# Two column tiles for the filter products, and work moved from ScalarE to VectorE, in an attention-and-filter kernel on eight cores

## The chip, the cores and the metric

One Trainium2 chip. The kernel runs on its 8 cores; each core takes one image batch entry (1 of 8) of `x` with all parameters, and nothing is exchanged between them. The metric is the time in microseconds on the device of the slowest core.

## What is computed

`x` is 8 x 512 x 128 x 128 in float32. Two layers are added to it one after the other, each behind a group normalisation over 32 groups of channels (`_gn`):

```
# layer 0: efficient attention, 8 heads of 64 channels, S = 128*128
A  = einsum('mi,bhis->bhms', Wa, xh) + ba
Bm = einsum('ni,bhis->bhns', Wb, xh) + bb
V  = einsum('ni,bhis->bhns', Wv, xh) + bv
G  = einsum('bhms,bhns->bhmn', A, softmax(Bm, -1))
Z  = einsum('bhmn,bhns->bhms', G, softmax(V, 2))
# layer 1: 12-tap filters, separable in rows and columns
y = upfirdn2d(x, up_filter, up=2, pad=(11,10,11,10), gain=4)
y = y + bias
y = clip(where(y >= 0, y, 0.2*y) * sqrt(2), -256, 256)
y = upfirdn2d(y, down_filter, down=2)
x = x + y
```

## The kernel before, in words

A core works through four units of 128 channels. A unit has an attention stage and a filter stage. Every engine's program is written out by hand with semaphores (`units` calls `attention(u)` and `filters(u, more)` on each engine), the loops are unrolled, and the order of an engine's work is the order of the lines. SP issues all loads, stores and the swaps below; it executes them in order too.

**Attention.** 32 blocks of four columns of the image (`NBLK`, `WB`). First pass (`attend_block`): scores, running maximum, exponential, transposes by TensorE, and `sum_block`, which multiplies 128 x 64 weights into either the lower or the upper 64 rows of PSUM (`m_ps[par][d, :]`). Second pass (`values`): per block `value` (fp32, 512 columns), `z`, `subtract_max`, `v_t`. `z(k, par)` is the second attention product: for each of the four columns one fp32 matmul with 128 x 128 weights `ev_` against `gaug` (128 x 130, both heads side by side, block diagonal, a column of ones for the sum in each). `norm_z` on VectorE inverts the sums and multiplies, `add_z` on GpSimd adds the result to `x`.

**Filters.** 16 batches (`NBAT`) of 8 images (`IMG`), an image being one channel's 128 x 128. Batch `g` is worked on while the rows of `g + 1` are prepared. For image `i` of a batch:

- `up_rows(g+1, i)` (TensorE, three fp16 matmuls with 266 columns into PSUM bank 6; the operands are split in a high and a low half: high x high, high x low, low x high), interleaved between those of `down_rows`.
- ScalarE copies bank 6 whole into `t1w[i % 2]` (`t1_whole`, L676, counted in `s_tw`) and as fp16 into `t1[..., 0, ...]` (`t1_high`, L680, counted in `s_th`). GpSimd subtracts the two into the low half (`t1_low`, L529, counted in `s_t1`). The next `up_rows` waits for `s_th`.
- `up_columns(g, i)` (TensorE, eight fp16 matmuls with 138 columns, `mm4`). For this the halves of `t1` must be swapped between the upper and lower 64 partitions: `swap_rows` on SP, three DMAs for each half batch of four images (L362 when four highs are done; L365 when that has landed and the four lows are done; L367). `up_columns` waits for them (`s_swt`) at `i == 0` and `i == 4` of the next batch.
- ScalarE adds the bias and bends (`yb`, L713), VectorE clips (`clip_image`, L286).
- `down_rows(g, i - 2)` (LAG of two images; four fp32 matmuls with 128 x 128 weights from `yb`, 64 or 69 columns), and for each pair of images six fp16 products with the remainder rows (`dr_2`). ScalarE and VectorE split the result in halves (`down_high` L695, `down_low` L1094).
- `down_columns` (fp16, 64 and 69 columns, six matmuls an image), `down_remainder`, `add_out` (VectorE, L1103), store.

An upsampled image has 266 columns and rows, 10 more than two tiles of 128. These 10 (`REM`) of the 8 images of a batch are worked on together as 80 rows (`RR`): `keep_rows`, `keep_columns`, `remainder_high`, `remainder_low` and `remainder_own` on GpSimd, `remainder_rows` and `remainder_columns` on TensorE.

**Normalisation for the filters.** Images of batch `j + 2` are normalised in float32 into `xn` (`norm` on ScalarE, L685, two halves a batch at images 0 and 4) and in fp16 into `xn_2` (`xn_high`, ScalarE, L690, images 2 and 6); GpSimd makes the low half (`norm_low`, L516) of both. Only one `xn` exists: `norm` waits for the GpSimd of the batch before (`s_xn`).

All matmuls go through `mm` (L1203), so their line is that of the helper; the tiles tell them apart. An fp32 matmul gives two records of MATMUL and two of LDWEIGHTS.

## Time and profile before

| | us |
|---|---|
| median of 3 runs | 1820.86 |
| lowest and highest | 1820.84, 1895.95 |
| profiled execution, time | 1821.46 |
| its span, slowest core (core 0) | 1819.7 |
| spans of the other cores | 1803.3 to 1818.7 |
| granted TensorE clock of the cores, share of full | 0.988 to 0.996 |

The span runs from the first to the last instruction of the profiled core; 1.8 us of the execution's time lie around it. The trace and the rows below are of core 0. PE is TensorE, PEld its weight loads, ACT ScalarE, DVE VectorE, POOL GpSimd.

### The profile page before, as it was taken

To read this page: it belongs to the slowest core of one execution; us is meant where nothing else is said; L and a number is where in the kernel's file an instruction comes from. 1 tells how busy PE (TensorE), PEld (TensorE's weight loads), DVE (VectorE), ACT (ScalarE), POOL (GpSimd) and SP (SyncE) were. 2 spreads that over 40 slices of the span, in tenths; PEclk is the share of its full clock that TensorE was granted. 3 is DMA by queue.
4 is the path that set the end of the run, shared out by engine and by line. 5 is a ranking of instruction groups with operands and counts; after the bars stand their busy time and mean duration, and the time that the engine had idled before them with its cause. 6 is when DMAs were issued, how large, how long until landed. Compare 5 with 4: busy or idle time off the path is not lost.

```text
span 1819.7 us, 53837 instructions; the slowest of 8 cores (1803.3 to 1819.7 us)
## 1 busy us (share of the span) xinstructions
PE 1663.5 (91%) x20800; PEld 1430.4 (79%) x20844; DVE 1263.3 (69%) x3092; ACT 1561.2 (86%) x3137; POOL 1245.0 (68%) x2155
## 2 busy tenths in 40 slices
PE   0699989999999989999999998999999998999998
PEld 0356689999956669999975667999996566899998
DVE  5796766666688676676679767766668967666654
ACT  0598889999888979999979897999988897999995
POOL 3256778888645768888845666878864566888884
PEclk9999999999999999999999999999999999999998
DMA  8500016555510004555540001555552000233332
GB/s 250 155 1 1 24 46 149 152 141 151 142 48 1 2 24 109 140 154 154 151 118 2 1 2 53 145 130 154 154 133 82 2 1 1 48 89 85 75 86 74
DMA packets 250930, 156.08 MB, mean 86 GB/s; under 512 B 10932, under 2 KB 242356, under 8 KB 250676
## 3 DMA queue, kind: packets, MB, share of 16 engines
q1 hardware_dynamic: 249280, 152.22, 32.2%
q8 instruction: 167, 2.74, 0.6%
q14 instruction: 87, 0.71, 0.2%
q10 hardware_dynamic: 1396, 0.41, 0.1%
HBM read 71.71 MB, written 33.55 MB: 58 GB/s over the span
## 4 chain that ended last, share of the span: by engine, by line
PE 60%; ACT 16%; DMA 7%; issue 6%; POOL 5%; SPq 4%; DVE 3%; POOLq 0%; DVEq 0%; ACTq 0%
PE ps L1203 56%; DMA p<-t 6%; PE ps L1258 4%; ACT t L636 3%; ACT yb L713 3%; ACT pt L676 2%; POOL t L529 2%; SPq L318 2%; ACT t L680 2%; ACT xb L641 2%; ACT tspr L645 1%; POOL t1r L535 1%; SPq L315 1%; ACT xn L690 1%; POOL xn L516 1%
## 5 line engine op out<-in xcount | busy, mean ns | idle before, releaser
L1203 PE MATMUL ps<-dn_t,yb 128*128 128x64 f32 (+1 forms) x4096 | 628.9, 257 | 0.0
L1203 PEld LDWEIGHTS ps<-dn_t,yb 128*128 128x128 f32 x4096 | 587.7, 192 | 1.9 <-issue 1.4
L1203 PE MATMUL ps<-up,xn 128*128 128x266 f16 x1536 | 409.5, 278 | 9.1 <-DVE xn L1083 5.8
L529 POOL TENSOR_TENSOR t<-pt,t 128x266 f16<-128x266 f32 x480 | 327.3, 682 | 125.7 <-ACT t L680 120.6
L713 ACT ACTIVATE yb<-ps,bias_b 128x532 f32<-128x532 f32 x512 | 363.3, 710 | 32.7 <-PE ps L1203 25.6
L286 DVE TENSOR_SCALAR yb<-yb 128x532 f32<-128x532 f32 x512 | 249.4, 487 | 162.2 <-ACT yb L713 160.8
L482 POOL TENSOR_TENSOR xh<-xh,pt 128x512 f32<-128x512 f32 x124 | 205.1, 1656 | 102.1 <-DVE pt L946 102.1
L1203 PE MATMUL ps<-up_a,t 128*128 128x138 f16 x1920 | 254.5, 223 | 17.1 <-DMA p<-t 16.8
L1203 PE MATMUL ps<-up_b,p 128*128 128x138 f16 x1920 | 254.3, 223 | 0.0
L472 POOL COPY xn<-xh 128x448 f32<-128x448 f32 x128 | 123.0, 961 | 189.7 <-PE ps L1203 134.1
L1203 PEld LDWEIGHTS ps<-up,xn 128*128 128x128 f16 x1536 | 221.8, 145 | 14.4 <-DVE xn L1083 6.9
L1094 DVE TENSOR_TENSOR z<-ps,z 128x512 f16<-128x512 f32 x256 | 175.6, 686 | 64.8 <-ACT z L695 59.2
L676 ACT ACTIVATE pt<-ps 128x266 f32<-128x266 f32 x480 | 189.7, 395 | 35.3 <-PE ps L1203 28.3
L680 ACT ACTIVATE t<-ps 128x266 f16<-128x266 f32 x512 | 198.2, 392 | 0.0
L1203 PEld LDWEIGHTS ps<-gaug,p 128*128 128x128 f32 x1024 | 133.2, 190 | 62.7 <-issue 40.6
L695 ACT ACTIVATE z<-ps 128x512 f16<-128x512 f32 x256 | 154.8, 605 | 16.1 <-PE ps L1203 16.1
L516 POOL TENSOR_TENSOR xn<-xn 128x256 f16<-128x256 f32 x240 | 165.3, 700 | 0.0
L1203 PEld LDWEIGHTS ps<-up_a,t 128*128 128x128 f16 x1920 | 143.2, 98 | 19.8 <-issue 17.5
L1203 PEld LDWEIGHTS ps<-up_b,p 128*128 128x128 f16 x1920 | 153.0, 97 | 0.0
L636 ACT ACTIVATE t<-xc,sc 128x512 f32<-128x512 f32 x128 | 150.0, 1172 | 0.0
L1203 PEld LDWEIGHTS ps<-xn,pt 128*64 128x64 f32 x2048 | 70.5, 138 | 98.6 <-issue 88.4
L493 POOL CAST yc<-yb 128x40 f16<-128x40 f32 x256 | 102.5, 400 | 61.4 <-DVE yb L286 61.4
(175 smaller groups left out, 3758.9 us busy)
## 6 DMA issues: line engine op xcount, KB each, us to landing
xc<-in_x SPq DMA_DIRECT2D x64, 512.0 KB, 5.3
xh<-in_x SPq DMA_DIRECT2D x60, 512.0 KB, 6.3
p<-t SPq DMA_DIRECT2D x240, 128.0 KB, 2.5
out<-xh SPq DMA_DIRECT2D x60, 512.0 KB, 3.9
t<-t SPq DMA_DIRECT2D x120, 128.0 KB, 2.5
xn<-in_x SPq DMA_DIRECT2D x8, 512.0 KB, 6.8
xh<-in_x SPq DMA_DIRECT2D x8, 256.0 KB, 4.0
out<-xh SPq DMA_DIRECT2D x8, 256.0 KB, 2.6
```

The source lines that it names most:

```text
L286: return nc.vector.tensor_scalar(v, v, CLAMP, -CLAMP, ALU.min, ALU.max)
L472: nc.gpsimd.tensor_copy(xhb[par][:, :, 0:P - LATE], xh_wc[:, bass.ts(k, WB), 0:P - LATE])
L482: nc.gpsimd.tensor_tensor(xv, xv, zs_[par][:].rearrange("p w h m -> p w (h m)"), ALU.add).then_inc(s_x1, 1)
L516: return nc.gpsimd.tensor_tensor(xn_2[:, par, 1, c, :], xn[:, c, :], xn_2[:, par, 0, c, :], ALU.subtract)
L529: nc.gpsimd.tensor_tensor(t1[:, par, 1, i, :], t1w[i % 2], t1[:, par, 0, i, :], ALU.subtract).then_inc(s_t1, 1)
L636: act.activation(xcb[r].rearrange("p (w h) -> p w h", w=WB), xc_wh[:, bass.ts(k, WB), :], ACT.Identity, bias=nm0).then_inc(s_xv, 1)
L676: act.activation(t1w[i % 2], ps[:, bank, 0:UP], ACT.Copy).then_inc(s_tw, 1)
L680: act.activation(t1[:, par, 0, i, :], ps[:, bank, 0:UP], ACT.Copy).then_inc(s_th, 1)
L695: act.activation(z1[:, p // 2, 0, p % 2 * 2:p % 2 * 2 + 2, :, :].rearrange("p r c h -> p (r c h)"), dz_ps[p % 2], ACT.Copy).then_inc(s_zh, 1)
L713: act.activation(yb[:, i % YRING, :, :], y_ps[i % 2], ACT.Prelu, alpha=SLOPE, bias=bias_b[:, bass.ds(c0 + i, 1)]).then_inc(s_y, 1)
L1094: nc.vector.tensor_tensor(lo, dz_ps[p % 2], hi, ALU.subtract).then_inc(s_z1, 1)
L1203: return nc.tensor.matmul(o, l, r, start=start, stop=stop, skip_group_check=share)
```

## The change

Four things.

1. Every matmul of the filter stage (with `means`, `keep_busy` and the averages) becomes two, each with 64 of the 128 weight columns and one half of the output's partitions (`mm2`). So that the remainder also has 128 rows, its 80 rows become 128 (`REMP = 16`), the added ones zero: set once at the start by three memsets on GpSimd.
2. `norm` of ScalarE goes to VectorE (`norm_next`), after the clips of images 0 and 4 (4 and 6 in a unit's first batch); `xn_high` stays on ScalarE at images 2 and 6 (5 and 7 in the first batch).
3. `t1_high` of odd images is made by VectorE from `t1w`, not by ScalarE from PSUM, behind `clip_image`, with a semaphore of its own (`s_tv`). `up_rows` of an even image then waits for the whole copy (`s_tw`) only.
4. `z` becomes 16 fp32 matmuls a block on four tiles of 64 x 64 (output half `q`, head `h`), without the zero blocks of `gaug`; the heads lie in two PSUM banks.

```diff
-RR = IMG * REM
+REMP = 16
+RR = IMG * REMP
...
-        z_ps = [ps[:, i:i + 2, :].rearrange("p b (w n) -> p (b w) n", w=2) for i in (2, 4)]
+        z_ps = [ps[:, i:i + 2, 0:WB * (HEAD + 1)].rearrange("p h (w n) -> p w h n", w=WB) for i in (2, 4)]
...
+        def even_highs(g, n):
+            unit, j = divmod(g, NBAT)
+            return unit * (IMG + (NBAT - 1) * HALF) + (IMG + (j - 1) * HALF + (n + 1) // 2 if j else n)
+
+        def odd_highs(g, n):
+            unit, j = divmod(g, NBAT)
+            return unit * (NBAT - 1) * HALF + (j - 1) * HALF + n // 2
...
@@ SP, batch
-                        sp.wait_ge(s_th, IMG * (g + 1) + HALF)
+                        sp.wait_ge(s_th, even_highs(g + 1, HALF))
+                        sp.wait_ge(s_tv, odd_highs(g + 1, HALF))
                         swap_rows(n, 1 - par, 0, 0)
...
@@ GpSimd
+            nc.gpsimd.memset(t1r[:], 0.0)
+            nc.gpsimd.memset(yc[:], 0.0)
+            nc.gpsimd.memset(yr[:], 0.0)
...
-                nc.gpsimd.tensor_tensor(yrb[:, par, :, :], v[:, 2 * P:UP].unsqueeze(2).to_broadcast([RR, REM, IMG]),
-                                        own[:].unsqueeze(1).to_broadcast([RR, REM, IMG]), ALU.mult).then_inc(s_yrc, 1)
+                nc.gpsimd.tensor_tensor(yrb[:, par, :, :], v[:, 2 * P:2 * P + REMP].unsqueeze(2).to_broadcast([RR, REMP, IMG]),
+                                        own[:].unsqueeze(1).to_broadcast([RR, REMP, IMG]), ALU.mult).then_inc(s_yrc, 1)
...
             def t1_low(u, g, i, par):
                 pool.wait_ge(s_tw, IMG * (g - u - 1) + i + 1)
-                pool.wait_ge(s_th, IMG * g + i + 1)
+                if i % 2:
+                    pool.wait_ge(s_tv, odd_highs(g, i + 1))
+                else:
+                    pool.wait_ge(s_th, even_highs(g, i + 1))
...
@@ ScalarE, batch
                             t1_whole(g + 1, i, 6)
-                            t1_high(g + 1, i, 1 - par, 6)
+                            if i % 2 == 0:
+                                t1_high(g + 1, i, 1 - par, 6)
...
-                        when = (4, 5, 6, 7) if first else (0, 2, 4, 6)
+                        when = (5, 7) if first else (2, 6)
...
-                            h, high = divmod(when.index(i), 2)
-                            if high:
-                                xn_high(j + 2, par, 1, h)
-                            else:
-                                norm(j + 2, 1, h)
+                            xn_high(j + 2, par, 1, when.index(i))
...
@@ VectorE
+                def norm_next(j, h):
+                    c = slice(h * HALF, (h + 1) * HALF)
+                    dve.wait_ge(s_xn, 2 * (NBAT * u + j - 1) + h + 1)
+                    nc.vector.tensor_scalar(xn[:, c, :], xh[:, bass.ds(j * IMG + h * HALF, HALF), :], r1[:, 1:2],
+                                            nmr1[:, 1:2], ALU.mult, ALU.add).then_inc(s_xs, 1)
...
+                def t1_high(g, i, par):
+                    dve.wait_ge(s_tw, IMG * (g - u - 1) + i + 1)
+                    nc.vector.tensor_copy(t1[:, par, 0, i, :], t1w[i % 2]).then_inc(s_tv, 1)
...
                         clip_image(g, i)
+                        if i % 2 and after(1):
+                            t1_high(g + 1, i, 1 - par)
+                        when = (4, 6) if first else (0, 4)
+                        if i in when and after(2):
+                            norm_next(j + 2, when.index(i))
...
@@ TensorE
+            def mm2(o, l, r, start):
+                for t in (slice(0, HEAD), slice(HEAD, P)):
+                    last = mm(o[t], l[:, t], r, start, True, share=True)
+                return last
+
             def mm3(o, lh, ll, rh, rl, first):
-                mm(o, lh, rh, first, True, share=True)
-                mm(o, lh, rl, False, True, share=True)
-                return mm(o, ll, rh, False, True, share=True)
+                mm2(o, lh, rh, first)
+                mm2(o, lh, rl, False)
+                return mm2(o, ll, rh, False)
...
                     for w in range(WB):
-                        last = mm(z_ps[par][:, w, 0:HPU * (HEAD + 1)], ev_[par][:, w * H:(w + 1) * H],
-                                  gaug[:].rearrange("p h m -> p (h m)"), True)
+                        for q, rows in enumerate(HALVES):
+                            for h, d in enumerate(HALVES):
+                                last = mm(z_ps[par][rows, w, h, :], ev_[par][d, w * H + q * HEAD:w * H + (q + 1) * HEAD],
+                                          gaug[d, h, :], w == 0, True, share=True)
...
@@ TensorE, up_rows
-                    pe.wait_ge(s_t1 if copied else s_th, IMG * g + i)
+                    if copied:
+                        pe.wait_ge(s_t1, IMG * g)
+                    elif i % 2:
+                        pe.wait_ge(s_th, even_highs(g, i))
+                    else:
+                        pe.wait_ge(s_tw, IMG * (g - u - 1) + i)
...
-                        mm(o[:, 0:DA], yb[:, i % YRING, 0, v], dn_t[:, DB - DA:DB], r == 0 and c == 0, True, share=True)
+                        mm2(o[:, 0:DA], yb[:, i % YRING, 0, v], dn_t[:, DB - DA:DB], r == 0 and c == 0)
```

In the same way `mm2` takes the place of `mm` in `mm4`, `keep_busy`, `means`, the averages, the rest of `down_rows` and of `up_rows`, and in `remainder_columns`.

## Rows read from the trace of the kernel before

**Rows 1.** The page, busy time, share of the span and instructions of each engine.

```profile
PE 1663.5 (91%) x20800; PEld 1430.4 (79%) x20844; DVE 1263.3 (69%) x3092; ACT 1561.2 (86%) x3137; POOL 1245.0 (68%) x2155
```

**Rows 2.** Windows of one batch: stretch, length, busy us (instructions) PE, PEld, DVE, ACT, POOL.

```profile
1700.00:1715.88 15.88, 15.60 (x244) 15.47 (x243) 8.88 (x23) 15.34 (x36) 13.47 (x27) 1.00 0.35 87
...
814.40:830.30 15.90, 15.63 (x245) 15.50 (x243) 12.15 (x24) 15.48 (x35) 13.56 (x28) 1.00 0.55 147
```

**Rows 3.** The page, chain that ended last, share of the span by line.

```profile
PE ps L1203 56%; DMA p<-t 6%; PE ps L1258 4%; ACT t L636 3%; ACT yb L713 3%; ACT pt L676 2%; POOL t L529 2%; SPq L318 2%; ACT t L680 2%; ACT xb L641 2%; ACT tspr L645 1%; POOL t1r L535 1%; SPq L315 1%; ACT xn L690 1%; POOL xn L516 1%
```

**Rows 4.** The tile `p`, which the swap writes: who waited for its DMA, landing.

```profile
  PE ps L1203: 16.8, 17
...
DMA to landing us min/median/max: 2.4/2.5/6.4
```

**Rows 5.** Timeline of PE, a batch of the last unit: start us, us, instructions.

```profile
1704.42 0.54 PE L1203 MATMUL ps<-dn,z 128*128 128x64 f16 x12
1704.80 0.28 PE L1203 MATMUL ps<-up_a,t 128*128 128x138 f16 x2
...
1705.29 0.38 PE L1203 MATMUL ps<-dn_t,yb 128*128 128x64 f32 x2
1705.51 0.28 PE L1203 MATMUL ps<-up,xn 128*128 128x266 f16 x1
1705.62 0.34 PE L1203 MATMUL ps<-dn_t,yb 128*128 128x69 f32 x2
1705.79 0.28 PE L1203 MATMUL ps<-up,xn 128*128 128x266 f16 x1
...
1710.07 0.30 PE L1203 MATMUL ps<-dr,xb 80*128 80x10 f16 x6
1710.23 0.28 PE L1203 MATMUL ps<-up_a,t 128*128 128x138 f16 x2
...
1714.31 0.40 PE L1203 MATMUL ps<-dn,yc 128*80 128x64 f16 x6
1714.54 0.28 PE L1203 MATMUL ps<-dn_rs,tspr 80*80 80x5 f32 x2
```

**Rows 6.** Timeline of PE in the first attention pass, round `sum_block`.

```profile
129.92 1.02 PE L1203 MATMUL ps<-t,wbs 128*128 128x512 f32 x2
130.87 0.69 PE L1203 MATMUL ps<-xn,pt 128*64 128x64 f32 x16
131.55 0.66 PE L1258 MATMUL ps<-ident,p 128*128 128x128 f32 x4
```

**Rows 7.** Timeline of ACT in the batch of rows 5.

```profile
1705.01 0.81 ACT L685 ACTIVATE xn<-xh,nmr,r 128x512 f32<-128x512 f32 x1
1705.72 0.70 ACT L713 ACTIVATE yb<-ps,bias_b 128x532 f32<-128x532 f32 x1
...
1706.67 0.39 ACT L680 ACTIVATE t<-ps 128x266 f16<-128x266 f32 x1
1706.94 0.60 ACT L695 ACTIVATE z<-ps 128x512 f16<-128x512 f32 x1
```

**Rows 8.** Lines of DVE by form: count | busy us, mean ns | idle before.

```profile
L286 DVE TENSOR_SCALAR yb<-yb 128x532 f32<-128x532 f32 x512 | 249.4, 487 | 162.2 <-ACT yb L713 160.8
...
L1076 DVE TENSOR_SCALAR xn<-xh,nm,r 128x512 f32<-128x512 f32 x8 | 4.4, 544 | 0.6 <-DVE nmr L1108 0.5
```

**Rows 9.** Timeline of SP, first half's swap in two batches.

```profile
782.19 0.60 SPq L362 DMA_DIRECT2D p<-t  x1
...
786.80 0.62 SPq L367 DMA_DIRECT2D p<-t  x1
...
1703.29 0.59 SPq L362 DMA_DIRECT2D p<-t  x1
```

**Rows 10.** Timeline of PE where the batch after the first of these begins.

```profile
789.41 0.28 PE L1203 MATMUL ps<-up_a,t 128*128 128x138 f16 x2 [0.29 <-DMA p<-t]
```

**Rows 11.** Timeline of PE in the second attention pass, `z` of one block.

```profile
622.20 1.06 PE L1203 MATMUL ps<-gaug,p 128*128 128x130 f32 x8
```

**Rows 12.** Timeline of ACT there, the exponential of the values.

```profile
621.05 0.69 ACT L654 ACTIVATE p<-ps,bv_col 128x512 f32<-128x512 f32 x1 [0.50 <-PE ps L1203]
```

More of the change, by code:

```diff
@@ L145, in attention_then_filters @@
         t1 = sb("t1", [P, 2, 2, IMG, UP], fp16)
[L146 removed]
+        t1r = sb("t1r", [P, 2, 2, REMP, IMG], fp16)
         yb = sb("yb", [P, YRING, 2, UP])
[L148 to L151 removed]
+        yc = sb("yc", [P, 2, 2, 2, REMP, IMG], fp16)
+        yr = sb("yr", [RR, 2, 2 * P + REMP])
+        yrb = (tspr[0][0:RR, :, :, :].rearrange("p w h m -> p (w h m)").bitcast(fp32)
+               .rearrange("p (t q i) -> p t q i", t=2, q=REMP))
         z1 = sb("z1", [P, 2, 2, HALF, 2, H], fp16)
@@ L244, in attention_then_filters @@
         s_th = sem("up_rows_high")
+        s_tv = sem("odd_up_rows_high")
         s_t1 = sem("up_rows_split")
@@ L490, in keep_columns @@
                     pool.wait_ge(s_yc, IMG * g + i + 1)
-                    high, low = (yc[:, par, t, :, :, i - 1:i + 1].rearrange("p c q i -> p i c q") for t in range(2))
+                    high, low = (yc[:, par, t, :, 0:REM, i - 1:i + 1].rearrange("p c q i -> p i c q") for t in range(2))
                     whole = yb[:, (i - 1) % YRING:i % YRING + 1, :, 2 * P:UP]
@@ L1124, in clip_remainder @@
                     dve.wait_ge(s_yr, g + 1)
-                    clip(yr[:, par, :]).then_inc(s_yrl, 1)
+                    clip(yr[:, par, 0:UP]).then_inc(s_yrl, 1)
                 def batch(j, par, before, after):
@@ L1358, in up_rows @@
                     o, high, low = s1_ps[:, 0:UP], xn_2[:, par, 0, i, :], xn_2[:, par, 1, i, :]
-                    mm(o, high, up_2[:, 0, :], True, True, share=True)
+                    mm2(o, high, up_2[:, 0, :], True)
                     yield
-                    mm(o, high, up_2[:, 1, :], False, True, share=True)
+                    mm2(o, high, up_2[:, 1, :], False)
                     yield
-                    mm(o, low, up_2[:, 0, :], False, True, share=True).then_inc(s_s1, 1)
+                    mm2(o, low, up_2[:, 0, :], False).then_inc(s_s1, 1)
                 def up_columns(g, i, par, swapped=None):
@@ L1424, in remainder_columns @@
                     pe.wait_ge(s_yrc, 3 * (g + 1))
-                    mm(bank[0:RR, H - DR:H], yrb[:, par, :, :].rearrange("p q i -> p (q i)"), dn_rs[:], False, True,
-                       share=True).then_inc(s_zrp, 1)
+                    mm2(bank[0:RR, H - DR:H], yrb[:, par, :, :].rearrange("p q i -> p (q i)"), dn_rs[:],
+                        False).then_inc(s_zrp, 1)
                 def group_average(q, first):
```

47 lines of the change are left out of this document (19 added, 28 removed).

## The prediction

> **What bounds the kernel now.** I read the page's engine line first [rows 1]: TensorE 91% busy, ScalarE 86%, VectorE and GpSimd near 68%. A share over the whole span hides the stages, so next came the windows, one batch of the filter stage wide [rows 2]. There TensorE is busy 15.60 of 15.88 us and ScalarE 15.34; GpSimd 13.47, VectorE 8.88 (12.15 in a unit that still gathers statistics for the next). Two engines are full side by side: relieving one alone would buy little, and the change relieves both. There are 64 batches, 16 in each of the four units. Third, the chain that ended last [rows 3]: 56% in the matmul helper, but 6% (109 us) in a DMA, the swap of halves that `up_columns` waits for. TensorE itself is shown waiting for it 17 times, 16.8 us in all [rows 4]. So a third thing stands close behind the two engines.
>
> **TensorE now, one batch.** Starts of neighbouring groups give the pace; durations overlap and don't [rows 5]. An fp32 matmul is two records: the first of an image 1705.29 to 1705.51, 0.22 us, the other three 0.17 (1705.62 to 1705.79): 0.73 an image, 5.84 a batch. Its moving side is as short as that of `down_columns`, which takes 0.03 us, so I read the rest as the passes of fp32 and the load of 128 fp32 weight columns, which a record in the middle of such a pair can't hide. `up_rows`: 24 of 0.11 = 2.7. `up_columns`: eight in 0.49, 64 of them 3.9. `down_columns`: twelve in 0.38, 48 of them 1.5. Remainder products on the rows: six in 0.16, 24 of them 0.6. The rest (three of 266 columns 0.34, six with `zr` 0.16, six with `yc` 0.23, `dn_rs` 0.14, averages 0.1) is 1.0. Sum 15.5 of 15.88 us; some 0.35 is waiting.
>
> **TensorE after.** Every product becomes two of 64 output rows. The trace of before has that form in the attention stage, in `sum_block` [rows 6]: 16 records of 128x64 weights, alternately to the two column halves, last 0.69 us, less the 0.23 us that one lasts 0.46 us from the first start to the last, 7.5 rounds of two: 0.06 us a round. Two halves do run together, and a round costs what one half costs. An fp32 matmul is two rounds, 0.12 us instead of 0.17 to 0.22: 64 rounds, 3.9 us, a gain of 1.9. Streams of 266 and 138 columns are bound by the stream: 0.115 and 0.063 us a round, 2.8 and 4.0 us, a loss of 0.2.
> The short fp16 products (48 with z, 24 `dr`, six `zr`, six `yc`: 84 rounds) are in no row in this form. Below: they keep 0.025 to 0.032. Above: 0.06, the fp32 half-load's round. Nearest is the product with 80 weight columns [rows 5], six in 0.23, 0.038 each; 64 columns of the same type should be no slower. I take 0.034: 2.85 us against 2.5 now. With 0.6 for the rest (1.0 less `zr` and `yc`) the batch is 3.9 + 2.8 + 4.0 + 2.85 + 0.6 = 14.1 us; bounds 13.7 and 16.3.
> The Trainium skill (TensorEngine Tiling (Array Packing), Gotcha 2) says that column tiling excludes the fast weight load, and its page TensorE: Matmul & The Clock Gate (LDWEIGHTS) prices a load at columns/1.2 ns. By that, 64 columns would be 0.053 us and the 84 rounds 4.5 us; by the same rule 80 columns would be 0.067, where the row has 0.038.
>
> **ScalarE.** By starts [rows 7] the copy `t1_high` is 0.27 us (1706.67 to 1706.94) and the normalisation 0.71 (1705.01 to 1705.72). Four of the one and two of the other leave: 2.5 us, from 15.3 to 12.9. It stops binding.
>
> **VectorE.** It gets them. The nearest row for the normalisation is L1076, 544 ns [rows 8], so 1.1 us; a copy of 266 is half of the clip's 532 columns at 487 ns [rows 8], 0.25 us with its start, four are 1.0. From 8.9..12.15 to 11..14.3 us. That would fill it in units 0 to 2, but durations overlap by some 0.1 us each, so some 13. It is in order, and each odd `t1_high` waits for ScalarE's whole copy: behind it stand `add_out`, statistics and the next clip. ScalarE writes the whole copy right after the bend that the clip waited for, so this wait is about 0.3 us, four times; cover is the LAG of two images before `down_rows` wants the clip. If that cover is gone, 0.2 to 0.5 us a batch.
>
> **GpSimd.** Its odd `t1_low` now follows VectorE instead of ScalarE, 0.1 to 0.3 us later; `remainder_own` grows from 80x80 to 128x128 elements, by 0.3 us at most. 13.5 becomes 13.8 us. Behind the last `t1_low` stands `keep_rows`, then `remainder_rows` on TensorE. I allow 0.4 us a batch for all such waits (0.35 today), floor 14.1 + 0.4 = 14.5 us, against 15.88.
>
> **What is late next: the swap.** SP moves three pieces: the first when four highs are done, the second when the first has landed, the third behind it. In a loaded batch the first is issued at 782.19, the third at 786.80 [rows 9], and TensorE goes on at 789.41, after 0.29 us of waiting [rows 10]: 7.2 us. Without any loads the same is two landings of 2.4 and 0.64 between, 5.5; landing is 2.5 in the median, up to 6.4 [rows 4]. The room for it, from the fourth high to the next batch, is 6.9 us in the quiet batch (1703.29 [rows 9], next batch 1710.23 [rows 5]), and it shrinks with the batch: 6.9 x 14.5/15.88 = 6.3, less 0.1 for the high that VectorE now makes. So 0.7 us of room goes. By the chain's 109 us at some 3 us a passage, 24 to 40 of 60 batches hang on it already and lose all of that; others begin to. The same megabytes also land in less time. I take 0.5 us a batch (bounds 0.1 and 1.0). Net gain 1.38 - 0.5 = 0.88 us, times 64: 56 us.
>
> **Second attention product.** Eight records of 128 weight columns in 1.06 us [rows 11], less 0.28 for the last one's own length and plus a step of 0.11, are 0.89 us a block; on four tiles eight rounds of 0.06, 0.48. But entering and leaving the tiled form costs: 129.92 to 130.87 is 0.95 where two 512-column streams of 0.43 are 0.86, so 0.09; from the last start (131.33) to the next group at 131.55 0.22 where a round is 0.06, so 0.16 [rows 6]; and the first load behind it is bare, which I estimate at one more round, 0.05. Together 0.3, so 0.1 us a block is left, and ScalarE waits for TensorE here once in two blocks, 0.50 us [rows 12]; it has the rest filled. 64 x 0.1 = 6 us at best; I take 4. Bounds: 27 gained were the switch free (64 x 0.42), 10 lost if four tiles pay twice.
> The filter stage stays in one form throughout, which is why also averages and `keep_busy` are split; but the last batch of a unit has untiled products of the next unit between its own, about six switches in three units at 0.3: 6 us lost.
> The Trainium skill (TensorEngine Tiling (Array Packing), Key Properties) says that changing the mode drains TensorE; the 0.22 us [rows 6] agree, and it speaks against this part.
>
> Added memsets at the start lie beside the loads of `xc`. The sum against the profiled execution's 1821.5 us: -56 - 4 + 6 = -54, 1767 us; the median shown is 1820.9, the same.
>
> **Rivals.**
> A, the forecast: TensorE still first, swap second: 1767; own range 1745 to 1790. Chance 0.45.
> B, the swap's room is enough, or contention doesn't grow: 64 x (1.38 - 0.1) = 82, with the attention part free of switch costs some 90: 1730. For it: 1.2 us of spare in quiet batches. Against: the 6% of the chain. Chance 0.18.
> C, a new bound comes at about 15.4 us: VectorE at 13 us with its ordered waits, or TensorE's short rounds at 0.05 (two starts of 0.025 each, since twice as many instructions must be issued, 84 x 0.016 = 1.35 us). Then 64 x (0.5 - 0.2) = 19 and no more: 1803. For it: 488 products in a batch where 244 stood [rows 2]. Chance 0.25.
> D, other side: loads of 64 fp16 columns cost as much as of 64 fp32 ones. The place is `down_columns` and the remainder products, the price 84 x (0.06 - 0.034) = 2.2 us a batch, TensorE 16.3 + 0.4 = 16.7 against 15.88: 0.8 x 64 = 51, less the 0.1 to 0.2 that the swap gives back and with nothing won in attention: 1865. It decides from a round of 0.051 up, where the floor reaches 15.9. Against it: 0.038 for 80 columns. Chance 0.1. The Trainium skill's price of a load, above, would make this case the true one; the trace disagrees with it so far.
> E, the change doesn't do what it says: fp16 halves don't run together, rounds double; the streams of 138 and 266 would add 6.8 us a batch: over 2200. Nothing but the absence of an fp16 row speaks for it. Chance 0.02.
>
> **How the numbers follow.** Predicted is A, 1767. The range leaves out D, E and the lower third of B, about a fifth in all: 1722 to 1818. Its ends are B with a little more gained in attention, and C at its mildest gain. About what a measurement of this kernel can tell from no change is 2%, 36 us: below 1784.4 lie most of A (0.42), B, and a little of C (0.04): 0.64. Within 2%: the rest of A, most of C, the mild end of D: 0.26. Slower: 0.10.
>
> **What would show it.** In a quiet batch of the last unit: about 14.5 us from batch to batch, fp32 pairs 0.12 us apart, `down_columns` groups at 0.034 a round (0.05: C; 0.06: D), ScalarE busy under 13.3 us. In units 0 to 2 the wait of TensorE for the swap DMA should rise from 17 times to over 35 and 30 us or more, and its share of the chain over 8%; if it falls, B. VectorE over 90% in a batch, or GpSimd's wait for VectorE's `t1_high` in place of ScalarE's at over 1 us a batch, would be C. In attention a block should stay within 0.1 us of 2.77. The forecast is wrong if a quiet batch lasts over 15.2 us.

## The result, and the profile after

The changed kernel takes 1903.7 us in the median (1898.5 to 1914.3), the kernel before on the same chip 1820.9: ratio 1.0462, 95% interval 1.0429 to 1.0495. It is slower by 4.6%; 1767 us was predicted, with 0.10 for slower. The profiled execution took 1898.5 us; its slowest core is read here. Some executions of every kernel run in a slower state at a lower granted clock (of the kernel before the one of 1895.95 us): the ratios leave these out, the medians don't.

The page after, busy time as in [rows 1], and its chain by engine and by line, as in [rows 3]:

```profile
PE 1565.9 (83%) x39484; PEld 1275.6 (67%) x39484; DVE 1395.3 (74%) x3444; ACT 1445.2 (76%) x2785; POOL 1272.7 (67%) x2158
...
PE 53%; ACT 13%; issue 11%; DVE 9%; POOL 6%; DMA 4%; SPq 3%; POOLq 0%; DVEq 0%; ACTq 0%
PE ps L1228 49%; PE ps L1289 4%; DMA p<-t 3%; ACT t L656 3%; POOL t L549 3%; DVE yb L289 3%; ACT yb L727 2%; SPq L330 2%; ACT xb L661 2%; ACT tspr L665 2%; DVE t L1104 1%; POOL t1r L555 1%; ACT pt L696 1%; ACT xn L704 1%; SPq L327 1%
```

The chain of the kernel before, by engine:

```profile
PE 60%; ACT 16%; DMA 7%; issue 6%; POOL 5%; SPq 4%; DVE 3%; POOLq 0%; DVEq 0%; ACTq 0%
```

TensorE has 98 us less work, ScalarE 116 less, as meant, and no engine reaches 85%. The kernel got slower with every engine less than full. The chain says where the time may lie: the swap's DMA fell from 6% to 3%, VectorE rose from 3% to 9%, and "issue", time in which an engine waits for nothing that the profile shows, from 6% to 11%.

Who waited for whom, after, longest first (us in total, times, longest):

```profile
PEld ps L1228 <- issue: 370.7, 346, 51.7
...
POOL t L549 <- DVE t L1104: 167.4, 190, 3.0
...
PE ps L1228 <- issue: 128.6, 106, 3.6
...
PE ps L1228 <- POOL t1r L555: 38.3, 51, 1.3
```

And before:

```profile
PEld ps L1203 <- issue: 231.3, 362, 55.1
...
PE ps L1203 <- POOL t1r L535: 11.8, 44, 0.4
```

The wait of PE on issue has no counterpart in the kernel before, whose list holds none. All but 2 us of it lie in the filter stages. The wait for GpSimd's `t1r` (`keep_rows`) grew too; it comes back below. Windows after (columns as in [rows 2]: length, busy us and instructions of PE, PEld, DVE, ACT, POOL, clock, DMA): one batch of the last unit, then the filter stages of the first and the last unit.

```profile
1695.86:1713.21 17.35, 14.28 (x494) 13.76 (x488) 14.26 (x29) 13.89 (x29) 15.42 (x31) 1.00 0.34 80
235.00:520.00 285.00, 227.26 (x7325) 218.23 (x7321) 198.71 (x448) 206.70 (x433) 208.16 (x409) 0.98 0.49 126
...
1625.00:1885.00 260.00, 225.12 (x7494) 217.78 (x7492) 189.71 (x413) 207.56 (x440) 215.86 (x419) 1.00 0.32 78
```

And of the kernel before, the filter stages of the first and the last unit:

```profile
240.00:500.00 260.00, 250.19 (x3754) 246.14 (x3752) 173.31 (x370) 242.16 (x530) 206.13 (x415) 0.99 0.54 136
1550.00:1806.00 256.00, 248.60 (x3748) 244.72 (x3746) 151.52 (x327) 237.97 (x528) 207.89 (x418) 1.00 0.32 77
```

TensorE is busy 0.80 of the first stage where it was 0.96. From the first clipping activation to the last, the four filter stages take 290, 284, 294 and 259 us; before 258, 259, 262 and 253. So 90 of the lost microseconds lie in three stages with loads beside them and 6 in the one without. The rest of the program gave back 19 of these 96: the spans are 77 us apart.

The timeline of TensorE after, inside the batch of that first window, against [rows 5] (start us, us, instructions, idle before):

```profile
1695.00 0.96 PE L1228 MATMUL ps<-dn,z 128*64 128x64 f16 x48
1695.77 0.27 PE L1228 MATMUL ps<-dr,zr 128*64 128x20 f16 x6
1695.86 0.32 PE L1228 MATMUL ps<-up_a,t 128*64 128x138 f16 x4
1695.99 0.31 PE L1228 MATMUL ps<-up_b,p 128*64 128x138 f16 x4
...
1704.52 0.36 PE L1228 MATMUL ps<-dr,xb 128*64 128x10 f16 x12
1706.22 0.31 PE L1228 MATMUL ps<-up_a,t 128*64 128x138 f16 x4 [1.34 <-DMA p<-t]
...
1710.60 0.30 PE L1228 MATMUL ps<-dn_t,yb 128*64 128x64 f32 x4
1710.71 0.30 PE L1228 MATMUL ps<-up,xn 128*64 128x266 f16 x2
1710.83 0.22 PE L1228 MATMUL ps<-dn_t,yb 128*64 128x69 f32 x1
1712.23 0.34 PE L1228 MATMUL ps<-dn_t,yb 128*64 128x69 f32 x3 [1.18 <-issue]
1712.36 0.95 PE L1228 MATMUL ps<-dn,z 128*64 128x64 f16 x47
```

The paces are those of the prediction. An fp32 product (four records) takes 0.11 us, 1710.60 to 1710.71; a round of 138 columns 0.06; 24 rounds of `down_columns` take 0.77, 0.032 each. Without its standstills (0.7, 0.2, 1.5 and 1.4 us by starts) this batch is 17.35 - 3.8 = 13.6 us; 14.1 had been forecast. The first of them is a wait for GpSimd (`xb`), the third one for the swap's DMA. The last is of another kind. At 1710.83 TensorE does one of the four records of a product, stands for 1.4 us and does the other three. No semaphore stands inside a product. The reading that the rest of this text tests: it had no instructions.

They come by a DMA queue of their own. The page's queue line, first before, then after (packets, MB, share):

```profile
q8 instruction: 167, 2.74, 0.6%
```

```profile
q8 instruction: 312, 5.11, 1.1%
```

5.11 MB in 312 packets is 16 KB each. The records of TensorE's queue are 42,700 before and 80,000 after, 256 to a fetch. I counted in the records of the trace the gaps of over 0.25 us ahead of a product or a load of weights that end 1.1 to 1.8 us after a fetch has landed: 33 of them before, 16 us, and 165 after, 178 us (each gap from the start of one record to the start of the next). Some of these meet a landing by chance: with the landings moved by 5 to 40 us against the trace the same count gives 33 gaps and 16 us before, so all of them, but after it 71 gaps and 50 us. Better than their time is therefore their place: 120 of the gaps after, 157 us, stand at one and the same position modulo 256 in the count of TensorE's records, the first instruction of a fetched block.

**Theory 1**: TensorE runs out of instructions. **Theory 2**: the high halves on VectorE make a chain (clip, high, GpSimd's low) that ends late. **Theory 3**, the prediction's own: the swap has too little room.

### The profile page after: what moved, and what is told of

The parts are those of the page before. It is cut to its first block, busy times and chain, and to the rows that moved or that the text cites. A ratio compares the mean times of both kernels' runs of the same rounds, so it can differ in the third digit from the quotient of the medians.

```text
span 1896.7 us, 91243 instructions; the slowest of 8 cores (1870.8 to 1896.7 us)
## 1 busy us (share of the span) xinstructions
PE 1565.9 (83%) x39484; PEld 1275.6 (67%) x39484; DVE 1395.3 (74%) x3444; ACT 1445.2 (76%) x2785; POOL 1272.7 (67%) x2158
## 3 DMA queue, kind: packets, MB, share of 16 engines
q8 instruction: 312, 5.11, 1.1%
## 4 chain that ended last, share of the span: by engine, by line
PE 53%; ACT 13%; issue 11%; DVE 9%; POOL 6%; DMA 4%; SPq 3%; POOLq 0%; DVEq 0%; ACTq 0%
PE ps L1228 49%; PE ps L1289 4%; DMA p<-t 3%; ACT t L656 3%; POOL t L549 3%; DVE yb L289 3%; ACT yb L727 2%; SPq L330 2%; ACT xb L661 2%; ACT tspr L665 2%; DVE t L1104 1%; POOL t1r L555 1%; ACT pt L696 1%; ACT xn L704 1%; SPq L327 1%
## 5 line engine op out<-in xcount | busy, mean ns | idle before, releaser
L1228 PE MATMUL ps<-dn_t,yb 128*64 128x64 f32 (+1 forms) x8192 | 521.5, 224 | 35.4 <-issue 35.2
L1228 PEld LDWEIGHTS ps<-dn_t,yb 128*64 128x64 f32 x8192 | 473.7, 139 | 41.8 <-issue 41.0
L549 POOL TENSOR_TENSOR t<-pt,t 128x266 f16<-128x266 f32 x480 | 335.3, 699 | 209.0 <-DVE t L1104 167.4
L1228 PE MATMUL ps<-up,xn 128*64 128x266 f16 x3072 | 390.6, 282 | 23.7 <-issue 16.1
L1228 PE MATMUL ps<-up_a,t 128*64 128x138 f16 x3840 | 277.6, 227 | 26.0 <-DMA p<-t 13.4
L1228 PE MATMUL ps<-up_b,p 128*64 128x138 f16 x3840 | 276.8, 226 | 15.0 <-issue 14.9
L1228 PEld LDWEIGHTS ps<-up,xn 128*64 128x64 f16 x3072 | 216.3, 112 | 30.5 <-issue 19.1
L1228 PEld LDWEIGHTS ps<-up_b,p 128*64 128x64 f16 x3840 | 198.3, 112 | 15.2 <-issue 15.2
L1228 PEld LDWEIGHTS ps<-up_a,t 128*64 128x64 f16 x3840 | 188.2, 112 | 29.4 <-issue 26.5
L1228 PE MATMUL ps<-dn,z 128*64 128x64 f16 (+1 forms) x6144 | 144.8, 197 | 48.3 <-issue 36.9
L1228 PE MATMUL ps<-t,wbs 128*128 128x512 f32 x256 | 135.5, 613 | 4.4 <-DVE xh L1123 2.9
```

Source lines behind the costliest of these rows:

```text
L549: nc.gpsimd.tensor_tensor(t1[:, par, 1, i, :], t1w[i % 2], t1[:, par, 0, i, :], ALU.subtract).then_inc(s_t1, 1)
L1228: return nc.tensor.matmul(o, l, r, start=start, stop=stop, skip_group_check=share)
```

## The experiments

All ratios are to the kernel before on the same chip. "Gaps" are counted as above, those by chance included; "stages" are the four filter stages as above. Gaps and stages are of one profiled execution each.

| kernel | median us | ratio (95%) | fetches | gaps, us | stages, us |
|---|---|---|---|---|---|
| before | 1820.9 | | 167 | 33, 16 | 258 259 262 253 |
| after | 1903.7 | 1.0462 (1.0429 to 1.0495) | 312 | 165, 178 | 290 284 294 259 |
| tiles alone | 1922.4 | 1.0569 (1.0547 to 1.0591) | 288 | 165, 187 | 290 307 286 259 |
| moves alone | 1842.6 | 1.0131 (1.0110 to 1.0152) | 167 | 41, 20 | 263 262 262 260 |
| attention alone | 1817.2 | 0.9983 (0.9969 to 0.9997) | 191 | 53, 28 | 269 258 260 253 |
| tiles and moves | 1920.2 | 1.0543 (1.0500 to 1.0587) | 288 | 162, 186 | 300 293 290 259 |
| tiles and normalisation | 1909.4 | 1.0496 (1.0444 to 1.0548) | 288 | 176, 186 | 287 288 290 258 |
| highs alone | 1837.2 | 1.0091 (1.0057 to 1.0125) | 167 | 40, 20 | 260 259 262 259 |
| highs ahead of the clip | 1832.3 | 1.0083 (1.0051 to 1.0116) | 167 | 45, 22 | 261 259 260 258 |
| normalisation alone | 1821.0 | 1.0000 (0.9978 to 1.0021) | 167 | 36, 18 | 259 259 259 253 |
| normalisation and attention | 1815.4 | 0.9972 (0.9943 to 1.0000) | 191 | 54, 29 | 259 261 263 253 |
| before, light loads | 1809.4 | 0.9954 (0.9926 to 0.9982) | 167 | 36, 17 | 254 253 253 253 |
| after, light loads | 1830.8 | 1.0055 (1.0034 to 1.0077) | 312 | 144, 116 | 266 266 266 261 |
| tiles and normalisation, light loads | 1830.5 | 1.0049 (1.0018 to 1.0079) | 288 | 150, 120 | 263 260 261 257 |
| after, third down product left out | 1847.3 | 1.0145 (1.0120 to 1.0169) | 284 | 136, 143 | 273 274 276 255 |

**The parts alone.** Tiles of the filter stage, without moves or attention:

```diff
 def mm3(o, lh, ll, rh, rl, first):
-    mm(o, lh, rh, first, True, share=True)
+    mm2(o, lh, rh, first)
...
```

> The filter stage on two column tiles alone: no work moves from ScalarE to VectorE, the second attention product stays untiled. TensorE then issues about 80,000 instructions where the kernel before issues 42,700. Theory 1 (TensorE is starved of instructions while its instruction queue refills, stalls the profile puts down to issue): the loss is in the tiles, so this kernel is slower than before by 3% to 6% (1875 to 1930 us), with over 60 stalls on issue of TensorE and over 90 us of them, and over 290 fetches of 16 KB. Theory 2 (the ordered waits between VectorE and GpSimd that the moves bring): the moves are what costs, so this kernel is as fast as before or faster, 1780 to 1830 us, as ScalarE at 15.3 us a batch then binds alone. Theory 3 (the swap of halves has less room): time within 1% of before with TensorE's wait for that DMA above 25 us.

1922 us, in theory 1's range; theory 2's and 3's values are missed. Its waits (us in total, times, longest):

```profile
PE ps L1208 <- issue: 144.2, 114, 4.5
...
PE ps L1208 <- DMA p<-t: 8.5, 12, 1.4
```

The swap's DMA holds TensorE for half as long as in [rows 4]: theory 3 falls. The whole loss is here without any move.

The moves without the tiles (the diff of `t1_high`, `norm_next` and their semaphores, all products still `mm`):

> The moves alone: float32 normalisation and every other high half by VectorE, all products untiled. Theory 1: TensorE issues no more instructions than before and loses nothing; TensorE binds at 15.5 us a batch, so the time is 1805 to 1822 us, no stalls on issue of TensorE, 167 fetches. Theory 2: GpSimd waits over 100 us for VectorE here too, and the time rises to over 1850 us. Theory 3: between the two, the wait for the swap's DMA stays near 17 us since the batch is no shorter.

1843 us lies between the theories. TensorE shows no wait on issue and 167 fetches, as theory 1 had said, but there is a loss of 23 us, 1.3%, which theory 1 doesn't have. GpSimd waits 118.2 us for VectorE's high half, as theory 2 had said, but that is no more than the 120.6 us that it waited for ScalarE's before: this wait doesn't measure the loss.

The second attention product on four tiles in the kernel before (`z_ps` and the loop over `HALVES`):

> The second attention product on four tiles alone, 32 records a block where 8 stood. The prediction gave 4 us of gain (bounds 27 gained, 10 lost). Theory 1: the attention stage has spare fetch time, so 1811 to 1825 us, with fewer than 10 stalls on issue more than before; if the switch of form costs more than 0.3 us a block, 1825 to 1835 us. Theories 2 and 3 have no part in it.

In range. The timeline of its second attention pass, to set against [rows 11]:

```profile
622.20 0.69 PE L1203 MATMUL ps<-gaug,p 64*64 64x65 f32 x32
623.31 0.40 PE L1203 MATMUL ps<-nident,tspr 128*128 128x128 bf16 x4 [0.41 <-ACT tspr L646]
...
625.29 0.70 PE L1203 MATMUL ps<-gaug,p 64*64 64x65 f32 x32
625.92 0.40 PE L1203 MATMUL ps<-nident,tspr 128*128 128x128 bf16 x4
```

From the start of `z` to the next group is 0.63 us where it was 0.89. In every second block TensorE then waits 0.41 for ScalarE, 60 times and 24 us in all. From block to block, by the starts of `z`, the mean went from 2.72 to 2.65 us, which is 8 us over the 128 blocks; the run gained 3. In this trace the first filter stage is longer, 269 us for 258, and TensorE waits 28.6 us, 35 times, for the swap's DMA, where [rows 4] have 16.8 and 17. So that wait varies by this much without any tile in the filter stage.

**Is it the length of the stream?** Two tries to lengthen it without touching the array. First, two empty instructions ahead of each product of the filter stage, on the kernel with the moves:

```diff
+def pm(o, l, r, start, stop=True, share=False):
+    for _ in range(2):
+        pe.nop(nofuse=True)
+    return mm(o, l, r, start, stop, share=share)
```

> The moves alone, and with each product of the filter stage two empty instructions of TensorE that touch no data, so that its stream is as long as in the changed kernel or longer while the array's work is that of before. Theory 1: stalls on issue appear with no column tile in the kernel, over 60 of them and over 60 us, over 300 fetches, and the time is more than 60 us above that of the moves alone. The rival to it, that the tiled form itself drains the array and so makes these stalls: fewer than 10 such stalls, and a time above the moves alone only by what the empty instructions take to issue, evenly in every batch. Theory 2 and 3: no more than 20 us above the moves alone.

1840 us, but with 172 fetches: nearly all of the empty instructions had been taken out before the program reached the chip. The run says nothing. Second, waits, of which two instructions per product stay, in the kernel before:

```diff
+    for _ in range(5):
+        pe.wait_ge(s_pad, 1)
```

> The kernel before, untiled, with five waits for an already raised semaphore ahead of each product of the filter stage; they compile to two instructions of TensorE's queue per product that touch no data, 27,700 in all, so the stream is some 70,400 instructions and 275 fetches of 16 KB against 42,700 and 167. Theory 1 (TensorE runs out of instructions at the end of a fetched block): stalls on issue of TensorE appear where the kernel before has none, over 60 of them, and over 50 of them start with the first instruction of a fetched block, 1.2 to 1.6 us after the fetch has landed; the time is 1850 to 1950 us. The rival (the tiled form itself drains the array): no stalls at block starts; any loss is spread evenly over the batches, the pace of each product being longer by what two queue instructions take.

4169 us: theory 1's time and its stalls are missed, and the picture is the one that the rival had drawn, an even loss. It doesn't speak for the rival either. The stream is as long as meant (275 fetches), but each added instruction costs (4169 - 1824) / 27,700 = 0.085 us, the lower clock of the products included, so that TensorE goes slowly instead of running short; 256 instructions now last 14.6 us, no gap beyond chance appears (40 gaps, 19 us), and the granted clock stands at the 1.2 GHz level, 0.50 of full, in the filter stage:

```profile
500.00:560.00 60.00, 55.25 (x273) 36.78 (x272) 11.94 (x28) 19.05 (x39) 15.23 (x33) 0.50 0.15 41
```

So it tells one thing of supply: a long stream alone makes no standstills, the rate would have to.

**The rate by itself.** Bursts of products that nothing waits for, in a stretch without loads:

```diff
 keep_busy(14)
+if u == 3:
+    for _ in range(1024):
+        mm(ps[:, 7, 0:DB], up_2[:, 0, 0:P], up_2[:, 0, 0:DB], True)
+    keep_busy(8)
+    for n, width in ((1024, DB), (512, UH), (256, UP)):
+        for _ in range(n):
+            for t in (slice(0, HEAD), slice(HEAD, P)):
+                mm(ps[t, 7, 0:width], up_2[:, 0, t], up_2[:, 0, 0:width], True, share=True)
+        keep_busy(8)
```

> The kernel before with four bursts of products that nothing waits for, at the start of the filter stage of the last unit, where no load runs: 1024 untiled of 69 columns (2,048 instructions), then in two column tiles 1024 rounds of 69 columns (4,096 instructions), 512 of 138 (2,048) and 256 of 266 (1,024). Array paces in short runs are 0.025 to 0.032 us for the untiled product and 0.0325, 0.061 and 0.115 us a round. Theory 1 (supply ends at one fetch of 256 instructions in some 3.4 us, 75 a microsecond): the second burst wants 123 a microsecond and gets no more than 75, so it lasts 52 to 60 us instead of 33, with a stall at nearly every fetched block of up to 1.4 us, and fetches 3.3 to 3.7 us apart; the third (65 a microsecond) keeps 0.061 to 0.065 us a round and the fourth 0.115. The first, at 63 to 80 a microsecond, is at the edge: 27 to 34 us. The rival (the supply is enough, stalls come from contention with data and from other engines): all bursts at the array's paces, 33, 31 and 29 us.

Windows of the first, second and third burst (columns as above):

```profile
1539.30:1571.80 32.50, 32.50 (x1022) 32.45 (x1020) 2.78 (x7) 2.23 (x3) 2.80 (x4) 1.00 0.01 4
1572.70:1630.20 57.50, 35.40 (x2035) 33.46 (x2035) 0.00 (x0) 0.00 (x0) 0.00 (x0) 1.00 0.02 4
1631.30:1662.00 30.70, 30.70 (x1018) 30.48 (x1017) 0.00 (x0) 0.00 (x0) 0.00 (x0) 1.00 0.02 4
```

And the timeline of the second:

```profile
1577.46 2.22 PE L1203 MATMUL ps<-up 128*64 128x69 f16 x128 [0.99 <-issue]
1580.93 2.22 PE L1203 MATMUL ps<-up 128*64 128x69 f16 x128 [1.25 <-issue]
1584.68 2.22 PE L1203 MATMUL ps<-up 128*64 128x69 f16 x128 [1.53 <-issue]
...
1603.13 2.22 PE L1203 MATMUL ps<-up 128*64 128x69 f16 x128 [1.80 <-issue]
```

The run took 1967 us, once. This is the theory seen bare. 128 products and their 128 loads are 256 instructions, one fetched block; the array is through in 2.22 us, and then it stands for 1.3 to 1.8 us, every time, with every other engine empty. Fifteen standstills make 33 us of work last 57.4: 4,096 instructions at 71 a microsecond, 3.6 us a block. The instruction queue's packets in this trace say what the 3.6 us are: a fetch begins 1.1 to 1.6 us after the first instruction of a block, it lasts 0.9 to 1.4 us, and the next block's first instruction comes 1.3 to 1.6 us after it has landed. These follow one another, so the limit is one such round trip for each block, and not the bytes that the queue can move. The first burst (0.0317 us a product, 63 instructions a microsecond) and the third (0.060 a round, 67) stay whole, the fourth has 0.113 a round. Both are in two column tiles, so the tiled form by itself, the rival of the two tries above, makes no standstills; and the second burst has them with the DMA engines 0.02 busy and no other engine at work, so contention isn't needed for them.

The Trainium skill (Runtime: NRT & Kernel Launch, section Instruction fetch mechanics) says that an engine's instructions come in 16 KiB blocks of 256 and that crossing a block's end costs one DMA tail-bump, mostly hidden. The block of 256 agrees with this trace. That it is hidden holds up to 67 instructions a microsecond here, and not for the second burst, where it costs 1.3 to 1.8 us each time; the measurement decides.

**Why worse beside loads?** The fetch itself takes no longer after than before (median 1.02 us after, 1.09 before). The loads of units 1 to 3 cut down, in the changed kernel and in the one before:

```diff
-sp.dma_start(xc[:, bass.ts(piece, n)], x_ch[u, :, bass.ts(piece, n)])
+m = n if u == 0 else 16
+sp.dma_start(xc[:, piece * n:piece * n + m], x_ch[u, :, piece * n:piece * n + m])
...
```

> The changed kernel with the loads of units 1 to 3 cut to small pieces (16 of 1024 columns of each piece of xc, one of eight images of each piece of xh); what those units compute is then from other data, their amount of work is the same. Theory 1 with slow fetches (instruction fetches wait behind the loads on the DMA engines): the filter stages of units 0 to 2 become like the last one, 259 us where they are 284 to 294, so the time falls by 70 to 90 us to about 1820, and the issue stalls fall from 106 to under 60. Theory 1 with late fetches (the next block is asked for too late, whatever the loads do): the stalls stay above 85 and the time above 1870 us. Theory 3 (the swap of halves behind the loads): TensorE's wait for that DMA falls from 13 us to near 6, and the time by no more than 10 us.

1831 us, 73 less, of which the gaps that follow a fetch give 62 (178 to 116). TensorE's waits:

```profile
PE ps L1230 <- issue: 67.6, 81, 3.5
...
PE ps L1230 <- DMA p<-t: 16.0, 22, 1.6
```

The time is nearer to the first form of theory 1; the 81 stalls lie between the two, nearer to the second. I had set them as alternatives, and both hold a part. The wait for the swap did not fall, which speaks against theory 3 again. And the stages don't become 259 but 266.

> The kernel before with the loads of units 1 to 3 cut to small pieces as in the light form of the changed kernel. With light loads the changed kernel took 1831 us, 73 us less than with full ones. Theory 1: the kernel before has no stalls to lose and gains only the swap's waits, 5 to 25 us, so 1795 to 1815; the changed form stays behind it even without the loads, since its supply of instructions ends at 15.1 us a batch or above. The rival (loads slow every kernel alike, the tiles are not special): 1745 to 1765 us here.

1809 us, within theory 1's range: loads cost the kernel before 10 us and the changed one 73. Since a fetch takes no longer beside loads (median 1.02 us with them, 1.05 without), its start would have to be late. The traces bear this out in good part. In the first three filter stages of the changed kernel 22 of 177 fetches begin when fewer than 40 instructions of the block are left, and the gaps behind these are 42 us; in the last stage, without loads, none of 59 does. The kernel with tiles and normalisation (below) has 16 such fetches with full loads, 32 us, and 7 with light ones, 15 us. What in the loads delays a fetch isn't shown.

**The moves taken apart**, in the untiled kernel: only the high halves (`t1_high` for odd images on VectorE), only the normalisation (`norm_next`):

> The kernel before with every other high half of the up rows copied by VectorE, the normalisation left to ScalarE. Both moves together cost 23 us (ratio 1.0131). Theory 2 (the chain VectorE clip, high half on VectorE, low half on GpSimd, kept rows, remainder product is what costs): most of it comes back here, 1832 to 1845 us, with GpSimd waiting over 90 us for VectorE's high half. The rival, that the normalisation on VectorE delays its clips: 1815 to 1825 us here.

> The kernel before with only the float32 normalisation moved to VectorE. Theory 2 (the high halves cost): 1805 to 1822 us, as 1.4 us a batch leave ScalarE and VectorE has room. The rival, that the normalisation delays the clips on VectorE: 1830 to 1845 us.

1837 (1.0091) and 1821 us (1.0000), both in theory 2's ranges: the highs cost, the normalisation doesn't. GpSimd's wait for VectorE's high half is in the first

```profile
POOL t L544 <- DVE t L1104: 144.7, 180, 3.6
```

where in the kernel before it waited 120.6 us for ScalarE's. TensorE's own wait behind it, for `t1r`, rises from 11.8 us to 16.6, and to 20.8 with both moves: that is part of the loss, and the rest has no cause that these runs show. The cast takes 383 ns on VectorE after, and the normalisation 631:

```profile
L1104 DVE CAST t<-pt 128x266 f16<-128x266 f32 x240 | 91.8, 383 | 10.2 <-ACT pt L696 9.9
L1092 DVE TENSOR_SCALAR xn<-xh,r,nmr 128x512 f32<-128x512 f32 x112 | 70.7, 631 | 0.0
```

Is it its place behind the clip? The two lines changed over:

```diff
-clip_image(g, i)
 if i % 2 and after(1):
     t1_high(g + 1, i, 1 - par)
+clip_image(g, i)
```

> The kernel before with every other high half on VectorE, now ahead of the clip of the same image in VectorE's order, where it stood behind it (ratio 1.0091). If it is the place behind the clip that makes GpSimd late: ratio 1.000 to 1.004, and GpSimd's wait for VectorE's high half under 90 us where it was 145. If the clip that comes later for it costs as much: 1.007 or more.

1.0083, and GpSimd waits 152.6 us: the second alternative. The order doesn't matter; VectorE then waits for ScalarE's whole copy instead, 171.3 us in 180 times, with the clip behind it.

**What is left of the parts together?** Without the attention part:

> The changed kernel with the second attention product untiled as before. Alone that product on four tiles gave 2 to 3 us (ratio 0.9983). Theory 1: 1903 to 1912 us, the attention stage being far below the supply limit. If its 6,000 further instructions cost supply there: 1890 to 1900.

1920 us, a miss: 8 above the range. By the ratios the attention part would be worth some 15 us beside the tiles and 3 alone, but the two intervals (up to 1.0495 and from 1.0500) all but touch, so the size is uncertain. I have no cause that I could show.

The third product of each group of the down filters left out (there and in their remainders `mm3s` stands for `mm3`):

```diff
+def mm3s(o, lh, ll, rh, rl, first):
+    mm2(o, lh, rh, first)
+    return mm2(o, lh, rl, False)
```

> The changed kernel without the third product (low half of the data by high half of the filter) of the down filters and their remainders: 28 rounds, 112 instructions a batch of some 1,100 are left out, and with them that part of the result's precision. Array-bound: the batch loses 28 rounds of 0.0325 us, 0.9 us, 58 us in all, 1846 us; less if VectorE or ScalarE bind. Theory 1 (supply-bound at 75 instructions a microsecond, less under loads): 1.5 us a batch, 96 us or more in all, 1800 to 1815 us, with fewer than 85 stalls on issue.

1847 us is the value of the array-bound form, and my time for theory 1 fell; only its number of stalls came, 83. It was wrong to multiply a mean rate: a block whose instructions are wanted slower than the supply gives nothing back when it gets shorter. The gaps gave 35 of the 56 us. The last unit gained 4 us where an array-bound one would have gained some 15, so the array isn't the limit there either. (The 1,100 instructions a batch of these expectations are too many: the trace has 956 records of TensorE a batch, and 484 before.)

Then the last question: neither highs nor loads.

> The filter stage on two column tiles and only the float32 normalisation moved; the high halves stay with ScalarE, the second attention product is untiled. Supply (instructions, and loads that delay their fetches) as the whole cause: no better than tiles with both moves, 1905 to 1925 us, and the last unit's batches stay at 15.3 us or above. The chain of high halves as a second cause, 6 to 9 us a unit as when it stood alone: 1885 to 1900 us, and the filter stage of the last unit falls from 259 us to 250 or less.

1909 us and a last stage of 258: both as supply alone had them. In the time the chain of highs can't be told under the tiles (1.0496 against 1.0543, with intervals that overlap). In the traces it can: TensorE waits 18.9 us for `t1r` here and 36.5 with the highs on VectorE, as in the changed kernel, 38.3.

> The same with the loads of units 1 to 3 cut to small pieces (their data, not their work, change). Without loads and without the chain of high halves only the supply of instructions in a quiet machine stays between this kernel and the forecast of 14.5 us a batch. Supply limit of 256 instructions in 3.4 to 3.6 us, 1,100 a batch: no batch under 14.7, filter stages of 243 to 252 us, 1775 to 1805 us in all. If the quiet supply costs nothing: stages of 230 to 236 us, 1730 to 1750 us. If the stages stay at 258 and above, a third cause holds them that no experiment so far has named.

1831 us, stages of 257 to 263: above the range that I gave for supply, at the edge of "a third cause". The gaps say which. 118 of them stand at one position modulo 256, 105 us, 1.6 us a batch; the mean batch of 16.3 us less 1.6 is 14.7, beside a forecast of 14.5 without them. By this subtraction, which no run without the gaps confirms, no new cause is left; I had taken the quiet supply for better than it is. That 14.7 lies so near to 14.5 is partly luck: with 13.6 us of array work it leaves an estimated 1.1 us a batch of waits on semaphores (`t1r` and the swap above all), where the forecast had 14.1 and 0.4.

The parts that cost nothing, together, over five rounds:

> The two parts that cost nothing alone, the normalisation on VectorE (ratio 1.0000) and the second attention product on four tiles (0.9983), without the filter's tiles and without the high halves: 1812 to 1820 us, ratio 0.996 to 0.999. If ScalarE's 1.4 us a batch counted beside a full TensorE, under 0.995.

0.9972 (0.9943 to 1.0000): at the edge of what can be told from no change, the lowest of the versions that load all their data, and not told from the attention part alone.

## Why the prediction was wrong

**TensorE's work, right to some per cent.** 13.6 us of products in a batch against 14.1; fp32 products at 0.11 against 0.12, small rounds at 0.032 against 0.034. Rival D (small loads as dear as fp32 ones) has nothing in the trace: the burst's round of two half products takes 0.032 us, no more than one whole product (0.0317). The Trainium skill (TensorE: Matmul & The Clock Gate, LDWEIGHTS (loading the stationary operand)) prices a load at its columns / 1.2 ns, by which I had estimated 0.053 us for 64; the trace disagrees, as two such loads and their products take 0.032. Nor was it rival E: halves do run together.

**The step that failed** is the floor: "I allow 0.4 us a batch for all such waits (0.35 today), floor 14.1 + 0.4 = 14.5 us". That assumed that 956 instructions a batch arrive as 484 had. The runs put 2.5 us a batch in its place: 157 us of gaps at the block's position in 64 batches. Taken out whole, which is an estimate, they would leave 1903.7 - 157 = 1747 us, between rivals A and B. Rival C held the right fact, "twice as many instructions must be issued", and priced it as the pace of a round (0.05 us), which it is not: rounds run at 0.032 and then stop at the block's end. It was in rows that I had: a queue line of instructions, 167 fetches in 1820 us, and short rounds of 0.034 us that want 118 instructions a microsecond.

The same 0.4 us was too small in a second place. In the last unit, where no load runs, the mean batch is 16.4 us, 1.9 over the floor, and the gaps at the block's position are 14 us in 16 batches, 0.9 each. Beside them TensorE waits there 11.7 us for `t1r` (3.6 before), 6.2 for the swap (0.3 before) and 3.6 for `xb`: ordered waits, as large as the lack of instructions. The prediction's sign for rival C was met too: GpSimd waits 167.4 us for VectorE's highs, 2.6 us a batch where over 1 had been named; but it was a weak sign, as before the change it had waited 1.9 a batch for ScalarE's.

**The swap**, the prediction's "what is late next", with 0.5 us a batch, was not late: 13.4 us of waits, 16 times, against 16.8 and 17 in [rows 4], where 30 and 35 had been forecast. "If it falls, B" was wrong as well: it fell and the kernel was no faster. Batches that became longer may have left it more room, but no run shows this: with the third product left out the wait is 31.9 us and 30 times at 17.3 us a batch, with the attention part alone 28.6 and 35 at 16.

**ScalarE and VectorE.** ScalarE fell by 116 us, 1.8 a batch, forecast 2.5. VectorE rose by 132 us, 2.1 a batch, as forecast (1.1 and 1.0), though its single instructions last longer than the rows that they were taken from: the cast 0.38 against 0.25, the normalisation 0.63 against 0.54. The ordered waits, for which the prediction had 0.2 to 0.5 us a batch "if that cover is gone", cost 23 us with both moves, 0.36 a batch, and 16 with the highs alone, in the untiled kernel; that size was right, and all but 0.05 of it was left out of the forecast's sum.

**Attention**: 3 us gained alone, 4 forecast, with the mechanism named (ScalarE takes back what TensorE gives). That the numbers agree is partly luck, as by the blocks 8 us were won there and some 5 lost elsewhere.

**The test it set itself**, wrong if a quiet batch lasts over 15.2 us, was met: the shortest of the last unit has 15.35, the mean 16.4.

## What to carry to other kernels

Before splitting products into tiles, divide instructions by time: count two for each product (load and product) and four for an fp32 one, and compare with what the chip delivered to TensorE here, 71 a microsecond with nothing else going on and less beside loads. Do this for every 256 instructions and not for the mean: 956 in the forecast 14.5 us are 66 a microsecond, below 71, and TensorE ran short all the same, because the runs of short products want 118. A tile that halves a product's time and doubles its instructions quadruples the rate. Where the profile shows a busy share that falls on every engine and "issue" in the chain, look for stops inside a group that no semaphore can explain, and count their distance in instructions.

## What the runs showed of the hardware that I had not expected

- TensorE gets its instructions in blocks of 256. In a quiet machine a block that is used up in 2.22 us is followed by 1.3 to 1.8 us of standing; at 3.84 us a block (the burst of 138 columns) there is none.
- A block takes one round trip: 1.1 to 1.6 us until its fetch begins, 0.9 to 1.4 us of fetch, 1.3 to 1.6 us until the first instruction, in the second burst.
- Loads make this worse though the fetch lasts no longer: 178 us of gaps with them, 116 without. Some fetches begin late, 22 of 177 with under 40 instructions left.
- A wait for a semaphore that is raised already, as an instruction of its own, made TensorE 0.085 us slower, in a stage where the granted clock was 0.50.
- In two column tiles a round of fp16 takes 0.032 us at 69 columns, 0.060 at 138 and 0.113 at 266; one untiled product of 69 columns takes 0.0317.
